# Attention of a vision tower: both filler blocks of q and k columns between the two turnings of P

**Profiler page.** How to read it: one execution, slowest core, us unless ns; L and a number is a source line. 1 busy time by engine, 2 the same in 40 slices (tenths; PEclk the granted TensorE clock), 3 DMA queues, 4 the chain that set the end, 5 groups by cost and what they waited for, 6 DMA issues and landing times.

```text
span 843.5 us, 17103 instructions
## 1 busy us (share of the span) xinstructions
PE 706.9 (84%) x5926; PEld 568.2 (67%) x5927; DVE 539.1 (64%) x1206; ACT 405.1 (48%) x1055; POOL 157.2 (19%) x282
## 2 busy tenths in 40 slices
PE   3898587667999999999999999786139999992998
PEld 2777487556868787777868686455137888882776
DVE  7959584356768676786768675636984444442665
ACT  3575254247667566675657575514343333331111
POOL 4000000010011111101111110121432223223451
PEclk9589999689999999999999999989558999996999
DMA  6100252320001010000000018124154656646674
GB/s 211 54 1 2 88 119 73 101 64 2 1 14 38 0 50 0 25 25 25 25 12 37 1 50 300 39 75 168 44 187 127 172 153 171 162 151 203 203 206 147
DMA packets 53082, 74.30 MB, mean 88 GB/s; under 512 B 24089, under 2 KB 26393, under 8 KB 52914
## 3 DMA queue, kind: packets, MB, share of 16 engines
q1 hardware_dynamic: 41362, 43.87, 15.9%
q0 software_dynamic: 5920, 19.40, 9.5%
q10 hardware_dynamic: 5760, 10.49, 3.2%
HBM read 45.42 MB, written 28.33 MB: 87 GB/s over the span
## 4 chain that ended last, share of the span: by engine, by line
PE 64%; DVE 17%; DMA 8%; ACT 4%; issue 4%; POOL 2%; SPq 1%; POOLq 0%; DVEq 0%; ACTq 0%
PE ps L1752 40%; PE ps L1840 7%; PE ps L1850 4%; DMA rows<-y_slots,slot_of 4%; PE ps L1833 3%; PE ps L2000 3%; DMA tok_dram<-so 3%; DVE ring L1243 2%; DVE ring L1244 2%; PE ps L1882 2%; DVE negmax L1304 2%; ACT prb L918 1%; DVE ew_lo L1599 1%; POOL rows L774 1%; PE ps L1696 1%
## 5 line engine op out<-in xcount | busy, mean ns | idle before, releaser
L926 ACT ACTIVATE pts<-ps 128x512 f32<-128x512 f32 x128 | 77.2, 603 | 120.3 <-PE ps L1840 120.3
L918 ACT ACTIVATE prb<-ps,negmax 128x257 f32<-128x257 f32 x256 | 117.9, 479 | 4.7 <-DVE negmax L1304 3.8
L1304 DVE TENSOR_REDUCE negmax<-ps 128x2 f32<-128x514 f32 x128 | 82.5, 687 | 35.1 <-PE ps L1833 35.1
L1840 PE MATMUL ps<-ident,prb 128*128 128x128 f32 x512 | 84.1, 288 | 9.3 <-DVE prb L1313 5.5
L1840 PEld LDWEIGHTS ps<-ident,prb 128*128 128x128 f32 x512 | 57.0, 143 | 34.3 <-issue 12.8
L1313 DVE TENSOR_SCALAR prb<-prb,rrec 128x258 f32<-128x258 f32 x256 | 73.5, 352 | 2.3
L1752 PE MATMUL ps<-ew_hi,xnT_hi 128*128 x160 | 66.9, 418 | 1.0 <-DVE xnT_lo L1489 1.0
L1050 ACT ACTIVATE rows<-ps 128x512 f32<-128x512 f32 x40 | 23.9, 598 | 87.5 <-DVE ps L1612 87.5
L1752 PE MATMUL ps<-ew_lo,xnT_hi 128*128 x160 | 63.5, 397 | 0.0
L1752 PE MATMUL ps<-ew_hi,xnT_lo 128*128 x160 | 63.5, 397 | 0.0
L1696 PE MATMUL ps<-ident,ring 128*128 128x128 f32 x384 | 47.8, 281 | 11.8 <-ACT rT L854 6.5
(11 more groups left out here) (372 smaller groups left out, 1872.7 us busy)
## 6 DMA issues: line engine op xcount, KB each, us to landing
y_slots<-rows ACTq DMA_DIRECT2D x40, 256.0 KB, 3.4
ew<-in_L_ffn_expert_w_dram SPq DMA_DIRECT2D x8, 1024.0 KB, 8.6
h_dram<-h_ob SPq DMA_DIRECT2D x17, 256.0 KB, 2.0
xn_dram<-tok SPq DMA_DIRECT2D x17, 256.0 KB, 2.2
tok_dram<-so SPq DMA_DIRECT2D x8, 512.0 KB
tok<-tok_dram SPq DMA_DIRECT2D x16, 256.0 KB, 4.4
h_early<-h_dram SPq DMA_DIRECT2D x9, 256.0 KB, 7.4
out_dram<-h_early SPq DMA_DIRECT2D x9, 256.0 KB
```

Of the source, the lines that this page charges most:

```text
L918: e = act.activation(prb[:, u % 2, j, 0:KEYS], ps[:, j, 0:KEYS], ACT.Exp, bias=negmax[:, u % 2, j:j + 1], accum_out=rowsum[:, u % 2, j:j + 1])
L926: act.activation(pts[:, slot:slot + 2, :, st * P:(st + 1) * P], ps[:, 4, :].rearrange("p (h t s) -> p h t s", h=2, t=HALVES), ACT.Copy).th ...
L1304: dve.tensor_reduce(negmax[:, u % 2, 2 * b:2 * b + 2], ps[:, 2 * b:2 * b + 2, 0:KEYS], AX_X, ALU.max, negate=True).then_inc(s["dve_max"], 1)
L1840: mm = pe.transpose(ps[:, 4, (2 * j + tt) * P:(2 * j + tt + 1) * P], prb[:, u % 2, 2 * b + j, tt * P:(tt + 1) * P], ident[:, :])
```

**Old kernel.**

| | before |
|---|---|
| time, median of 3 | 845.4 us (845.2 to 845.91) |
| profiled execution: its time, its span | 845.3 us, 843.5 us |
| TensorE matmul busy | 706.9 us (84%) |
| VectorE busy, ScalarE busy | 539.1 us (64%), 405.1 us (48%) |
| copy of turned P (L926) on ScalarE | x128, mean 603 ns |
| exponentials (L918) on ScalarE | x256, mean 479 ns |
| TensorE busy in 353 to 399 us, granted clock | 44.68 of 46.00 us, 1.00 |
| ScalarE and VectorE busy in the same stretch | 30.55 us, 33.75 us |

**Task.**

```python
h = tok(x, ...)                              # 8 images, 256 tokens of 512
h = concatenate([cls_tok, h], axis=1)        # 257 tokens
h = h + attn(layernorm(h), ...)              # 16 heads of 32
h = h + ffn(layernorm(h), ...)               # 8 experts, 2 chosen for each token

def attn(x, ...):
    q = ((x @ Wq.T + bq).reshape(b, s, h, dh)) * cos(rot)
    k = ((x @ Wk.T + bk).reshape(b, s, h, dh)) * sin(rot)
    v = (x @ Wv.T + bv).reshape(b, s, h, dh)
    scores = einsum('bshd,bthd->bhst', q, k) / sqrt(dh) * spiral_weight
    P = softmax(scores, axis=-1)
    return einsum('bhst,bthd->bshd', P, v).reshape(b, s, d) @ Wo.T + bo
```

**Patch.** In units 5, 6, 7 and 0, where two blocks of q and k columns are due, the second block is moved on TensorE from behind the second turning to the front of it. On ScalarE both high parts now follow the exponentials, ahead of the copy of the second turning. VectorE's order is the same.

```diff
--- before.py
+++ after.py
@@ -938,14 +938,6 @@
             def body(c, first, last):
                 for u in range(UNITS):
                     n = c * UNITS + u
-                    if u == 1 and not first:
-                        hi_qk(c, 7)
-                    if u == 0 and not first:
-                        hi_qk(c, 5)
-                    if u == 6 and not last:
-                        hi_qk(c + 1, 1)
-                    if u == 7 and not last:
-                        hi_qk(c + 1, 3)
                     pc, pu = (c - 1, UNITS - 1) if u == 0 else (c, u - 1)
                     turning = u > 0 or not first
                     if turning:
@@ -958,10 +950,14 @@
                         act.wait_ge(s["pe_p_turned"], 2 * n - 2)
                         act.wait_ge(s["pool_key_col"], n - 1)
                     exp_unit(c, u)
+                    if u == 0 and not first:
+                        hi_qk(c, 6)
+                        hi_qk(c, 7)
+                    if u >= 5 and not last:
+                        hi_qk(c + 1, 2 * (u - 5))
+                        hi_qk(c + 1, 2 * (u - 5) + 1)
                     if turning:
                         keep_pt(pc, pu, 1)
-                    if u == 0 and not first:
-                        hi_qk(c, 6)
                     if u == 1:
                         if not first:
                             hi_ot(c - 1, 3)
@@ -978,16 +974,10 @@
                         if not last:
                             hi_xT((c + 1) * HALVES + 1, 7, 1)
                     if u == 5:
-                        if not last:
-                            hi_qk(c + 1, 0)
                         hi_ot(c, 0)
                     if u == 6:
-                        if not last:
-                            hi_qk(c + 1, 2)
                         hi_ot(c, 1)
                     if u == 7:
-                        if not last:
-                            hi_qk(c + 1, 4)
                         hi_ot(c, 2)
 
             body(0, True, False)
@@ -1903,6 +1893,7 @@
 
                     if u == 0 and not first:
                         next_qk(c, 6)
+                        next_qk(c, 7)
                     if u == 1:
                         if not first:
                             pe.wait_ge(s["dve_oT_low"], c * KC - 1)
@@ -1930,23 +1921,31 @@
                         if not last:
                             next_qk(c + 1, 0)
                         pv(c, 0)
+                        if not last:
+                            if first:
+                                pe.wait_ge(s["dve_cls_pT"], c + 1)
+                                qk(c + 1, 1, 6)
+                            else:
+                                next_qk(c + 1, 1)
                     if u == 6:
                         if not last:
                             next_qk(c + 1, 2)
                         pe.wait_ge(s["dve_oT_low"], c * KC + 1)
                         pv(c, 1)
+                        if not last:
+                            next_qk(c + 1, 3)
                     if u == 7:
                         if not last:
                             next_qk(c + 1, 4)
                         pe.wait_ge(s["dve_oT_low"], c * KC + 2)
                         pv(c, 2)
+                        if not last:
+                            next_qk(c + 1, 5)
 
                     if turning:
                         pe.wait_ge(s["act_pT_kept"], 2 * n - 1)
                         turn_p(pc, pu, 1)
 
-                    if u == 0 and not first:
-                        next_qk(c, 7)
                     if u == 1:
                         pe.wait_ge(s["dve_qk_low"], (c + 1) * 2 * KC)
                         if first:
@@ -1960,16 +1959,6 @@
                     if u == 4 and not first:
                         pe.wait_ge(s["dve_residual"], c * HALVES - 1)
                         project(c - 1, 1, 6)
-                    if u == 5 and not last:
-                        if first:
-                            pe.wait_ge(s["dve_cls_pT"], c + 1)
-                            qk(c + 1, 1, 6)
-                        else:
-                            next_qk(c + 1, 1)
-                    if u == 6 and not last:
-                        next_qk(c + 1, 3)
-                    if u == 7 and not last:
-                        next_qk(c + 1, 5)
 
             body(0, True, False)
             with pe.Fori(1, NB - 1) as c:
```

**After the run.** The kernel now needs 0.68% more time.

The changed kernel takes 852.04 us, the median of four runs (851.27 to 852.85), against 845.3 us (844.93 to 845.91) before: a ratio of 1.0068, 95% interval 1.0042 to 1.0093. It is slower by 6.7 us. The forecast was 853.2 us, slower by 7.8.

A forecast was written before the change was run, and what follows sets the result against it. TensorE was taken to bound the kernel where the change acts. 7.3 us (units 5, 6, 7) plus 1.3 (unit 0) made 8.6, less about 0.8, giving about 853.2 us, between 850.0 and 855.8; slower 0.93.

The forecast's parts named there:

- That TensorE bounds this stretch: Looped images of attention: TensorE runs almost without a gap, so reordering gains only if a wait goes and costs any new wait.
- the new wait is for the copy of bank 4: Between second turning and next unit's first: only the scores remain, so TensorE must wait for ScalarE to copy out bank 4.
- Its size in units 5, 6 and 7: Units 5, 6 and 7 of seven images: 2.89 us in place of 2.54, 0.35 more, 21 times: 7.3 us.
- 1.37 us: Time from second turning to next first turning, read between units 2 and 3 and used for the new order.
- the 1.97 in the sum: Old order, units 5, 6 and 7: second turning and the block behind it, taken as 1.97 us.
- the sum: Extra time over seven images: 7.3 us from units 5, 6 and 7 plus 1.3 from unit 0, together 8.6 us.
- 0.8 us had been taken off in one lump: Estimated deduction from 8.6 us: the turning behind P·V hands over a little more slowly, and that gap may go.
- The 0.18 us more that unit 0 was to take: End of unit 0, where the turning already stood late (2.71 us): 0.18 us added, 7 times: 1.3 us.
- 1.52 us: New order: time from the start of a filler block to the turning behind it, taken as 1.52 us.
- no hand-over behind P·V would give back 0.4 us: From P·V to a block of columns: no TensorE gap seen that the new order removes, so no 0.4 us saved per unit.
- that rival: Shorter hand-over from P·V to a block saves 0.4 us a unit, paying for the new wait: 843.5 us; faster had 0.03.

**Why the prediction was nearly right.**

The main cause of the slower time, shown by shortening and by lengthening it, is a new wait of TensorE. A turning is a group of four transposes of P; each unit has two, and both go into PSUM bank 4, which ScalarE has to copy out in between. In four of the eight units both filler blocks (12 matmuls of q or k columns each) now stand ahead of the second turning. So only the scores (0.57 us) are left between it and the first turning of the next unit, and TensorE waits some 0.2 us until ScalarE has copied the bank out. From turning to turning it is 1.29 us. With only half of the bank copied in three units, the same order had 1.09 us and an image took 47.17 instead of 47.70 us. With the copy made twice in the four units it had 1.77 us and the image grew by 1.97 us, four times 0.49. With P·V behind the turning to cover the copy, and VectorE's order mended, the image took 46.95 us as before and the kernel 0.9981 of the time before, though both blocks still stood between the turnings. Two units were then 0.13 us shorter than before and two others 0.10 and 0.14 us longer, by waits for VectorE.

Step by step:

- That TensorE bounds this stretch, and that a reordering can therefore only cost what a new wait adds: right for this order, in which an image went from 46.95 to 47.70 us with the same work. But with P·V behind the second turning units of 5.50 us were seen, against 5.63, so an order of the groups can be worth some 0.1 us a unit without a wait that goes.
- That the new wait is for the copy of bank 4: right. TensorE's weight loads waited for it 38 times in place of 14.
- Its size in units 5, 6 and 7, forecast as 0.35 us: too large. It was 5.86 against 5.63 us, 0.23 us. The distance from turning to turning was taken as 1.37 us from the one place where it was seen, between units 2 and 3; there the trace's own bracket named VectorE's scaled P as what came last. Where the copy alone decides it is 1.29, which is 0.08 us in each unit. The rest is the turning behind P·V in the old order: with the block behind it, it took 2.02 us (404.90 to 406.92) in place of the 1.97 in the sum. For this 0.8 us had been taken off in one lump; 21 times 0.05 is 1.05. Eighteen looped units and the three of the first image, which took 17.94 us in place of 17.05, give about 5.0 us in place of 7.3 - 0.8 = 6.5.
- The 0.18 us more that unit 0 was to take: wrong, 0.01 (4.65 against 4.64). This is the step that failed. The sum put a turning's hand-over in front of the second block, 1.52 us, though the two blocks now run into each other, and the second takes 1.43 (413.15 to 414.58); and it used 1.37 for 1.29. That unit 0 is free holds only beside the other three: with the change in unit 0 alone its second block waited for VectorE's k columns in bank 6 and the unit took 4.98 us.
- That no hand-over behind P·V would give back 0.4 us: right. The second block stands 1.01 us behind the start of P·V, as the turning did. The price given for that rival, 843.5 us, does not come out of its own terms: 0.4 us in 21 units is 8.4 us, which takes the 8.6 of the sum down to 0.2, about 845.6 us.
- The sum: 7.8 us forecast, 6.7 measured; the two traces differ by 7.5 (spans of 843.5 and 851.0 us). Of these 5.3 us have come by the transposes of the class row in the last image (519.2 and 524.5 us). Another 1.5 us come from there to the first turning behind attention (565.8 and 572.6 us), where the code is the same and nothing was forecast, and 0.7 us behind that. The granted clock in the three stretches of 10 us from 540 us on was 0.84, 0.72 and 1.00 before and 0.60, 0.67 and 0.88 after; that this makes the 1.5 us is not shown. With the shortened copy it was 0.83, 0.83 and 1.00, much as before in sum, and the end of attention took 1.1 us less than before. So the mechanism alone gives about 850.6 us, and that the total came out nearer to the forecast is luck.

The Trainium skill, "Perfetto Trace Analysis", section "Matmuls", says that independent groups should rotate through different PSUM banks so that the evacuation of one overlaps the matmuls of the next. The trace agrees from its other side: with all turnings in one bank, 0.2 us of each of these evacuations was left uncovered. "PSUM — Partial Sum Buffer" of the Trainium skill, section "PSUM bank collisions raise a hardware error", says that PSUM is to be guarded by bank (and quadrant), not by address. By that rule, the unused columns of the score banks are no second place for the turned P, since ScalarE and VectorE read those banks; this was not tried, and no run here shows it.

**What to carry to other kernels.**

Before moving filler on a saturated engine, look at what it hides, not at where it stands: where a PSUM bank is used again, the next use can start only after the first use and the copy out of the bank (1.29 us from start to start here), and what stands in between has to fill that time. A block that is taken from such a gap opens it. When one gap is closed, look at the next bank's reader at once: P·V put behind the turning covered the copy and thereby uncovered VectorE's read of bank 6, and a swap of two VectorE operations in two units was worth 4.4 us in six images. An engine's idle time may not be free either: ScalarE's copy made twice in the old order, where nothing waits for its end, cost 1.13 us an image through what stood behind it. Take the price of a wait from a place where that wait alone decides, and when a part of a change looks free, don't conclude that it is so alone: with unit 0 changed alone the kernel took 1.0036 of the time before.

**What was not expected of the hardware.**

The same pair of turnings took 1.29 us from start to start in the looped images, and 1.39 and 1.38 us in the written-out first image of the changed kernel (207.29 to 208.68, 213.22 to 214.60), where a bracket names the copy. It was 1.38 in the written-out last image too (510.04 to 511.42). The copy started as early and was as long; what is longer is the time from its end to the waiting turning, 0.15 us (208.53 to 208.68) against 0.06 in the loop (405.31 to 405.37). The reason is open.

The end of attention, where TensorE has idle stretches, took different times with the same code. From the last of VectorE's small copies to the first turning behind attention it took 565.8 - 520.2 = 45.6 us before, 572.6 - 525.6 = 47.0 in the changed kernel, and 567.2 - 522.7 = 44.5 with the shortened copy. The granted clock from 540 to 550 us was 0.84, 0.60 and 0.83 in these three. The spread is of the size of what is studied here; whether the change itself shifts it is not shown.
